# Layer-0 attention: bias tables fetched a pair earlier, bias corners as full-width products

## The edit

The relative scores, and the slanted write of them to HBM, are made for pair P+2 during pair P, so q has three buffers; the read of the slanted table of pair P+1 is issued at the start of pair P instead of in its middle. The 32 table additions are spread over units 20 to 61, with up to two in a unit, instead of two in each of units 44 to 59. The upper corner product uses 128 table columns as weights instead of 32, without a position in the array. The lower one takes its weights from small tables of 128 rows that are zero except in the last 32 columns, filled by VectorE copies once a pair. The slanted read of the strips (`diag`) is issued ahead of the loads of the next pair instead of behind them; transposes and band products come two units later. Three buffers are shared with others to make room (abs_ with abt, of with ea, ob with eb), which changes what their waits are for.

```diff
@@ -542,10 +542,12 @@
     wins = lambda u: int(nwin[-1]) * (u // NU) + int(nwin[u % NU])
     msks = lambda u: int(nmsk[-1]) * (u // NU) + int(nmsk[u % NU])
     NA = 4
-    FLIP_AT, REL_AT, BAND_AT = (16, 19), (21, 22, 24, 26), (35, 38, 42, 45)
-    INV_AT, FAR_AT, FILL_AT, FAR_TAB_AT = 20, 28, 44, (43, 22, 51)
+    FLIP_AT, REL_AT, BAND_AT = (18, 21), (23, 25, 27, 29), (37, 40, 44, 47)
+    INV_AT, FAR_AT, FAR_TAB_AT = 22, 35, (50, 24, 53)
+    OTHER_AT = FLIP_AT + BAND_AT + FAR_TAB_AT + (INV_AT, FAR_AT, 32, 33, 48, 49)
+    FILL_AT = sorted([k for k in range(20, 62) if k not in OTHER_AT] + [26, 42, 46, 56])
     with ExitStack() as ps:
-        qq = [pr.sbuf(ps, f"b_q{i}", [128, T], BF16) for i in range(2)]
+        qq = [pr.sbuf(ps, f"b_q{i}", [128, T], BF16) for i in range(3)]
         k0 = [pr.sbuf(ps, f"b_k0{i}", [128, T], BF16) for i in range(2)]
         k40 = [pr.sbuf(ps, f"b_k40{i}", [128, T], BF16) for i in range(2)]
         vc = pr.sbuf(ps, "b_vc", [128, T], BF16)
@@ -558,14 +560,15 @@
         strip = [pr.sbuf(ps, f"b_strip{i}", [128, NT * 2 * 192], BF16) for i in range(2)]
         ab = pr.sbuf(ps, "b_ab", [128, NT * 2 * MR], BF16)
         abt = pr.sbuf(ps, "b_abt", [2 * MR, T], BF16)
-        abs_ = pr.sbuf(ps, "b_abs", [2 * MR, T], BF16)
+        abs_ = abt
+        low = [[pr.sbuf(ps, f"b_low{i}{h}", [128, 4 * 128], BF16) for h in range(2)] for i in range(2)]
+        lz_ok, lo_ok = pr.sem("b_lz_ok"), pr.sem("b_lo_ok")
         ea = [pr.sbuf(ps, f"b_ea{i}", [128, T], F32) for i in range(2)]
         eb = [pr.sbuf(ps, f"b_eb{i}", [128, T], F32) for i in range(2)]
         zc = pr.sbuf(ps, "b_zc", [128, 32], F32)
         zr = pr.sbuf(ps, "b_zr", [128, 32], F32)
         rz = pr.sbuf(ps, "b_rz", [128, T], F32)
-        of = pr.sbuf(ps, "b_of", [128, 512], F32)
-        ob = pr.sbuf(ps, "b_ob", [128, T], BF16)
+        ob = [eb[i][:].bitcast(BF16)[:, 0:T] for i in range(2)]
         sc = [pr.psum(ps, f"b_sc{i}", [128, 1024]) for i in range(2)]
         oo = [pr.psum(ps, f"b_oo{i}", [128, 512]) for i in range(3)]
         rp = pr.psum(ps, "b_rp", [128, 512])
@@ -585,7 +588,7 @@
         W_AT = {3: (0, 0), 4: (0, 1), 6: (0, 2), 9: (1, 0), 10: (1, 1), 12: (1, 2), 29: (2, 0), 31: (2, 1), 33: (2, 2)}
         R_AT = {60: 0, 61: 1, 62: 2}
         z_ok = pr.sem("b_zero")
-        qk_ld, v_ld = pr.sems("b_qkld", 2), pr.sem("b_vld")
+        q_ld, k_ld, v_ld = pr.sems("b_qld", 3), pr.sems("b_kld", 2), pr.sem("b_vld")
         one_ok, kf_ok, vf_ok = pr.sem("b_one"), pr.sem("b_kf_ok"), pr.sem("b_vf_ok")
         qk_ok, ex_ok, av_ok = pr.sem("b_qk_ok"), pr.sem("b_ex_ok"), pr.sem("b_av_ok")
         mk_ok, wn_ok, ev_ok = pr.sem("b_mk_ok"), pr.sem("b_wn_ok"), pr.sem("b_ev_ok")
@@ -603,6 +606,10 @@
                     for tile in (v0[i], v40[i]):
                         ins = g.memset(AP(tile, 64, [[NT * 192, 128], [192, NT], [1, 64]]), 1.0)
                 ins.then_inc(one_ok, 1)
+                for i in range(2):
+                    for h in range(2):
+                        ins = g.memset(low[i][h][:].bitcast(F32), 0.0)
+                ins.then_inc(lz_ok, 1)
                 g.memset(strip[0][:].bitcast(F32), 0.0)
                 g.memset(strip[1][:].bitcast(F32), 0.0).then_inc(z_ok, 1)
                 g.drain()
@@ -658,12 +665,16 @@
             blk.gpsimd(pool_prog)
 
             def sp_prog(s):
-                def load(P):
+                def load_q(P):
+                    if P >= 3:
+                        s.wait_ge(qk_ok, NU * (P - 2))
+                    s.dma_start(out=qq[P % 3][:], in_=d["h_qk"].ap()[P // NPAIR, P % NPAIR, :, 0, :]).then_inc(q_ld[P % 3], 16)
+
+                def load_k(P):
                     i, sq, p = P % 2, P // NPAIR, P % NPAIR
                     if P >= 2:
                         s.wait_ge(av_ok, NU * (P - 1))
-                    s.dma_start(out=qq[i][:], in_=d["h_qk"].ap()[sq, p, :, 0, :]).then_inc(qk_ld[i], 16)
-                    s.dma_start(out=k0[i][:], in_=d["h_qk"].ap()[sq, p, :, 1, :]).then_inc(qk_ld[i], 16)
+                    s.dma_start(out=k0[i][:], in_=d["h_qk"].ap()[sq, p, :, 1, :]).then_inc(k_ld[i], 16)
                     far_v(P, 0)
 
                 def far_v(P, j):
@@ -730,8 +741,6 @@
 
                 def shift_in(P):
                     s.wait_ge(at_wr, 16 * (P + 1))
-                    if P >= 1:
-                        s.wait_ge(bd_ok, 4 * P)
                     for h in range(2):
                         s.dma_start(out=abs_[MR * h:MR * h + MR, :],
                                     in_=AP(d["h_ab"].ap().tensor, ((P % 2) * 2 * MR + h * MR) * ABROW + 64 + 20,
@@ -739,20 +748,25 @@
 
                 def store(P):
                     s.wait_ge(fin_ok, 4 * (P + 1))
-                    s.dma_start(out=d["h_o"].ap()[P // NPAIR, P % NPAIR], in_=ob[:]).then_inc(o_st, 16)
-
-                load(0)
+                    s.dma_start(out=d["h_o"].ap()[P // NPAIR, P % NPAIR], in_=ob[P % 2]).then_inc(o_st, 16)
+
+                load_q(0)
+                load_k(0)
+                load_q(1)
+                skew_out(0)
                 far_v(0, 1)
-                skew_out(0)
                 skew_in(0)
+                skew_out(1)
                 for P in range(NP + 1):
                     if P >= 1:
                         strips(P - 1, 3)
                         sums(P - 1)
+                        diag(P - 1)
                     if P + 1 < NP:
-                        load(P + 1)
-                    if P >= 1:
-                        diag(P - 1)
+                        skew_in(P + 1)
+                        load_k(P + 1)
+                    if P + 2 < NP:
+                        load_q(P + 2)
                     if P < NP:
                         strips(P, 0)
                     if P >= 1:
@@ -761,17 +775,19 @@
                         shift_in(P - 1)
                     if P + 1 < NP:
                         far_v(P + 1, 1)
-                        skew_out(P + 1)
-                        skew_in(P + 1)
                     if P < NP:
                         strips(P, 1)
+                    if P + 2 < NP:
+                        skew_out(P + 2)
                     if P >= 1:
                         store(P - 1)
                     if P < NP:
                         strips(P, 2)
                 s.wait_ge(o_st, 16 * NP)
+                for i in range(3):
+                    s.wait_ge(q_ld[i], 16 * len(range(i, NP, 3)))
                 for i in range(2):
-                    s.wait_ge(qk_ld[i], 32 * NP // 2)
+                    s.wait_ge(k_ld[i], 16 * NP // 2)
                 s.wait_ge(v_ld, 32 * NP)
             blk.sync(sp_prog)
 
@@ -782,9 +798,11 @@
                     qt, ci = UN[v]
                     q0 = qt * 512
                     if v == 0:
-                        pe.wait_ge(qk_ld[i], 32 * (P // 2 + 1))
+                        pe.wait_ge(q_ld[P % 3], 16 * (P // 3 + 1))
+                        pe.wait_ge(k_ld[i], 16 * (P // 2 + 1))
                         pe.wait_ge(kf_ok, P + 1)
                         pe.wait_ge(tf_ok, 32 * (P + 1))
+                        pe.wait_ge(lo_ok, P + 1)
                     if u >= 2:
                         pe.wait_ge(ex_ok, u - 1)
                     kc = slice(ci * 128, ci * 128 + 128)
@@ -795,7 +813,7 @@
                             for h in range(2):
                                 hr = slice(64 * h, 64 * h + 64)
                                 ins = pe.matmul(sc[u % 2][:, h * 512 + a:h * 512 + b], tab[hr, kc],
-                                                qq[i][hr, q0 + a:q0 + b], start=first, stop=False,
+                                                qq[P % 3][hr, q0 + a:q0 + b], start=first, stop=False,
                                                 skip_group_check=True, tile_position=(64 * h, 0))
                             first = False
                     for bs in ((ci,), (ci + 1, ci - 1)):
@@ -810,12 +828,12 @@
                                 ins = pe.matmul(s_[:, c:c + 128], tb[:, base + 32:base + 160], t["ident"][:],
                                                 start=False, stop=False, skip_group_check=True)
                             elif b == ci + 1:
-                                ins = pe.matmul(s_[96:128, c:c + 32], tb[:, base:base + 32], t["ident"][:, 0:32],
-                                                start=False, stop=False, skip_group_check=True, tile_position=(0, 96))
+                                r = 32 * (b % 4)
+                                ins = pe.matmul(s_[:, c:c + 32], low[i][h][:, b // 4 * 128:b // 4 * 128 + 128],
+                                                t["ident"][:, r:r + 32], start=False, stop=False, skip_group_check=True)
                             else:
-                                ins = pe.matmul(s_[0:32, c + 96:c + 128], tb[:, base + 160:base + 192],
-                                                t["ident"][:, 96:128], start=False, stop=False, skip_group_check=True,
```

(73 more changed lines are left out.)

## The program it belongs to

```python
pos = jnp.arange(S)
idx = jnp.clip(pos[None, :] - pos[:, None], -MAX_REL, MAX_REL) + MAX_REL      # MAX_REL = 20
rk2 = rel_k[idx]; rv2 = rel_v[idx]
attn1 = jnp.einsum('bhqd,bhkd->bhqk', q, k)
attn2 = jnp.einsum('bhqd,qkd->bhqk', q, rk2)
attn = jax.nn.softmax((attn1 + attn2) / scale, axis=-1)
w1 = jnp.einsum('bhqk,bhkd->bhqd', attn, v)
w2 = jnp.einsum('bhqk,qkd->bhqd', attn, rv2)
```

## The kernel as it stood

| what | value |
|---|---|
| median of 3 runs | 4398.17 us |
| lowest, highest | 4385.28, 4568.49 us |
| the profiled execution | 4377.61 us |
| its span, slowest core (7) | 4376.1 us |
| spans of the eight cores | 4301.2 to 4376.1 us |
| PE, DVE, ACT, POOL busy over the span | 86%, 52%, 47%, 15% |
| exponential of one unit (L910), count, mean | 1024, 1023 ns |
| first and last score product | 511.3 and 1769.8 us |

### Profiler output for the unedited kernel

How to read it: one execution, slowest core, us unless ns; L and a number is a source line. 1 busy time by engine, 2 the same in 40 slices (tenths; PEclk the granted TensorE clock), 3 DMA queues, 4 the chain that set the end, 5 groups by cost and what they waited for, 6 DMA issues and landing times. The chain is left out here.

```text
span 4376.1 us, 68377 instructions; the slowest of 8 cores (4301.2 to 4376.1 us)
## 1 busy us (share of the span) xinstructions
PE 3773.3 (86%) x21434; PEld 1613.7 (37%) x21434; DVE 2258.0 (52%) x3845; ACT 2065.5 (47%) x2336; POOL 644.8 (15%) x806
## 2 busy tenths in 40 slices
PE   2999598998999799498668857886999999999998
PEld 1444233333333233143333323332444444444443
DVE  3675365665665565266866457651333333333333
ACT  2666387886888688211444534452222222222222
POOL 1000112221222122000344214430000000000000
PEclk8999799999999899799877978698999999999999
DMA  9998456656657655576301231025221231221212
GB/s 214 277 289 276 165 175 194 200 169 170 203 176 199 164 163 154 144 216 216 119 23 38 59 118 46 28 59 161 76 75 44 75 71 48 75 63 56 75 46 61
DMA packets 471044, 566.74 MB, mean 130 GB/s; under 512 B 308104, under 2 KB 365448, under 8 KB 454920
## 3 DMA queue, kind: packets, MB, share of 16 engines
q1 hardware_dynamic: 438344, 429.17, 33.8%
q0 software_dynamic: 32352, 133.19, 10.9%
HBM read 346.33 MB, written 184.49 MB: 121 GB/s over the span
## 5 line engine op out<-in xcount | busy, mean ns | idle before, releaser
L910 ACT ACTIVATE b_ex<-b_sc 128x1024 bf16<-128x1024 f32 x1024 | 1007.9, 1023 | 250.3 <-PE b_sc L813 125.5
L836 PE MATMUL b_oo<-b_ex,b_v 128*128 128x512 bf16 (+3 forms) x2528 | 652.4, 353 | 15.4 <-DVE b_ea L982 12.7
L2008 PE MATMUL g_pgu<-g_wg,g_xq 128*128 128x512 fp8e4 x2048 | 485.4, 380 | 23.5 <-DMA g_wu<-h_wu 22.9
L2076 DVE TENSOR_TENSOR g_gu<-g_pgu,g_sg 128x512 f32<-128x512 f32 x256 | 176.6, 691 | 626.7 <-PE g_pgu L2008 601.6
L2008 PE MATMUL g_pgu<-g_wu,g_xq 128*128 128x512 fp8e4 x2048 | 483.8, 379 | 0.7 <-DVE g_gu L2076 0.7
L2047 ACT ACTIVATE g_sg<-g_pgu,g_sga 128x512 f32<-128x512 f32 x256 | 175.7, 687 | 630.5 <-PE g_pgu L2008 628.9
L797 PE MATMUL b_sc<-b_q,b_k 64*128 64x512 bf16 (+3 forms) x2432 | 418.3, 361 | 44.2 <-DVE b_t L927 29.5
L2021 PE MATMUL g_pd<-g_wd,g_hT 128*128 128x512 fp8e4 x2048 | 448.9, 380 | 4.9 <-DMA g_hT<-g_hq 4.9
L650 POOL COPY b_strip<-b_ex 128x320 bf16<-128x320 bf16 (+2 forms) x352 | 196.9, 559 | 930.3 <-ACT b_ex L910 900.6
L2008 PEld LDWEIGHTS g_pgu<-g_wg,g_xq 128*128 128x128 bf16 x2048 | 200.6, 98 | 266.5 <-issue 26.1
L2021 PEld LDWEIGHTS g_pd<-g_wd,g_hT 128*128 128x128 bf16 x2048 | 200.8, 98 | 248.0 <-issue 7.7
(11 more groups left out here) (221 smaller groups left out, 5132.7 us busy)
## 6 DMA issues: line engine op xcount, KB each, us to landing
h_t<-b_rsb SPq DMA_DIRECT2D x32, 768.0 KB, 10.6
b_t<-h_t SPq DMA_DIRECT2D x32, 768.0 KB, 7.3
a_x<-x SPq DMA_DIRECT2D x32, 512.0 KB, 17.5
q_w<-wg POOLq DMA_DIRECT2D x16, 1024.0 KB, 11.2
h_qk<-a_qk SPq DMA_DIRECT2D x64, 256.0 KB, 9.4
h_v<-a_v SPq DMA_DIRECT2D x16, 1024.0 KB, 14.5
q_w<-wu POOLq DMA_DIRECT2D x16, 1024.0 KB, 10.1
q_w<-wd POOLq DMA_DIRECT2D x16, 1024.0 KB, 9.8
```

Source lines behind the costliest of these rows:

```text
L836: ins = pe.matmul(o_[:, a:b], tab[:, ci * 192 + 64 * h:ci * 192 + 64 * h + 128], ex[u % NA][:, h * 512 + a:h * 512 + b], start=(v % 16 == ...
L910: a.activation(ex[u % NA][:], sc[u % 2][:], AT.Exp, scale=0.125).then_inc(ex_ok, 1)
L2008: ins = pe.matmul(pgu[bank][:], xqT[G % 2][:, k * 512 + r * 128:k * 512 + (r + 1) * 128], w_[:, k * INNER + c * 512:k * INNER + (c + 1) * ...
L2076: v.tensor_tensor(gu[:, c * 512:(c + 1) * 512], pgu[2 * (n % NB) + 1][:], sg[n % 3][:], ALU.mult).then_inc(gu_ok, 1)
```

## On the chip

The kernel now needs 0.58% less time.

The changed kernel took 4366.76 us. Against the kernel before that is a ratio of 0.9942, with a 95% interval of 0.9921 to 0.9964: faster by 0.6%, some 25 us, where 95 to 110 were forecast.

A forecast was written before the change was run, and what follows sets the result against it. TensorE was taken to bound layer-0 attention; strip read 40 to 50 us, masks about 30, clock perhaps 10 and corners about 15, with small new costs, were summed to 95 to 110 off 4398: 4294 us, range 4250 to 4355.

The forecast's parts named there:

- What bounds the phase: Layer-0 attention: TensorE bounds at 1.127 us a unit, ScalarE's exponential takes 1.023; about 105 us are stalls and slow clock.
- The strip read: Before the transposes, TensorE waits 50 us for the slanted strip read behind three loads; issued first, 40 to 50 us return.
- The masks: VectorE waits 24 us for the slanted table, TensorE 41 for masks; earlier read and spread additions return about 30 us.
- The new waits: New costs called small: eight VectorE copies a pair, off the path, and about 2 us ahead of the first unit.
- its sentence on the other side: Slower case: crowded queues keep strips slow, VectorE waits delay masks, full-width weights cost more; 4410 us, chance 0.03 slower by over 2%.
- Two units later: Before the transposes, the strip read is wanted two units later, part of the 40 to 50 us expected back.
- Corners: Corner products: tiling change costs 0.1 us in 22 units of 16 pairs, up to 35 us; exponential's pace leaves about 15.
- The clock: Attention phase: TensorE's granted clock, 0.90 in the stretch after a stall, no longer falls; perhaps 10 us back.

The follow-up runs named there:

- the last step: Kernel with the three edits, strips, q, v, table issued in that order and k loaded mid-pair: 4290.04 and 4294.48 us, 0.979 of the kernel before.

## Looking back

### Why the prediction was wrong

The main cause: the change moved TensorE's waits instead of removing them. In the attention phase it took away 73 us of waits (25 for the slanted read of the probabilities' strips, 48 for masks, mean of the cores) and made 97 us of new ones (51 for q, 33 more for evacuations of the value products, 13 for the bias tables at the end of a pair). All in all TensorE was idle 129 us instead of 114. The phase became 31 us shorter all the same, and the kernel faster by 0.6%, ratio 0.9942, since TensorE's busy time fell by 46 us, 39 of them with the new corner products. With the transfers at the start of a pair put in the order of use, k loaded later, the last bands earlier and the table's use later, the kernel took 4290 and 4294 us where the kernel before took 4386. So 93 of the forecast 95 to 110 us came back once these transfers and operations stood in other places.

- **What bounds the phase.** Said: TensorE, busy 77 of 80 us in a stretch without long waits, with about 105 us of stalls and slow clock in the phase. This held. Taking waits away shortened the phase each time: from 1208.9 us to 1181.2 with q loaded first, to 1151.6 with the whole order of use, and TensorE waited for exponentials only 5.6 us in the changed kernel and 8.0 with the whole order of use (means of the cores).
- **The strip read.** Said: it is issued ahead of the loads, 40 to 50 us come back. The mechanism was right: the read lands in 5.3 us instead of 12.8 and is waited for no more, and on the kernel before that one move alone gave 0.9954 (0.9936 to 0.9972). The size was read from the slowest core, 50 us; the mean of the eight is 25.
- **The masks.** Said: VectorE no longer waits 24 us for the slanted table, so about 30 of TensorE's 41 us at masks come back. All came back, 48 us on the mean. The earlier table read and the spread additions were not run alone; when v was issued last and VectorE waited for it, 45 us of waits for masks stood there again.
- **The new waits. This is the step that failed.** Said: new costs are small, eight copies a pair and 2 us at the start. That sentence priced the added operations and not the places to which transfers and operations were moved. At the start of a pair SyncE now issues the strip read, the table, k, v and q, 3 MB behind the strips where it was 1.5 MB. q for two pairs ahead is last, lands 17 us after its issue instead of 6, and is wanted at unit 23. With q alone moved to the front its wait went from 51 us to nothing and the kernel took 0.9884 of the kernel before (0.9842 to 0.9927); then the table and v were late. The forecast had put just this crowding into its sentence on the other side, for the strips, and gave it no term in the sum. The terms that it did add (40 to 50, 30, 10 and 15, less 2) come to 93 to 103 us and not to 95 to 110.
- **Two units later.** Said: the strips are wanted two units later, as a help to their read. The band products moved with them. Shifting the last two bands from units 42 and 45 to 44 and 47 put VectorE's last band, 2.1 us, directly before the evacuation of unit 48. With these two back at 42 and 45 the waits for evacuations fell from 46 to 27 us and the kernel took 0.9916 (0.9888 to 0.9945). No step of the forecast asked what stands behind a moved operation on its engine.
- **Corners.** Said: the tiling change costs 0.1 us a unit, up to 35 us of TensorE's time, and the exponential's pace leaves 15 of them. With the old corners put back the phase was 14.7 us longer, so the size came out, by luck, for its reason did not hold: TensorE's own work is 39 us shorter with the new corners, and 24 us of it were lost in longer waits for transfers and evacuations; its waits for exponentials are 5.6 and 6.4 us. The ratios, 0.9964 and 0.9942, have intervals that overlap, and the 14.7 us come from one trace of each kernel. The forecast also took the 0.22 us from the diagonal to the corner for the price of the two diagonal products, and with full-width corners the same two take 0.12 us, so in a unit with a diagonal the saving is 0.20 us, half of it ahead of the corner. The Trainium skill, page "TensorEngine Tiling (Array Packing)", section "Key Properties", says that a change of the tiling mode drains the engine. The trace agrees, 0.37 us from the diagonal to the value product before and 0.17 after, though no run changed the position in the array without the width of the weights.
- **The clock.** Said: 10 us back. Nothing came back: the phase's granted clock was 0.948 before and 0.946 after, with waits of about 5 us for q in place of those for the strips. It rose as waits went: 0.960 with q first, 0.969 with the three edits at once (q first, last bands earlier, table's use later), 0.978 with the whole order of use.

That the order of issue decides is in line with the Trainium skill, page "DMA: Bandwidth & Descriptors", section "Queues, rings and completion order": on each DMA engine, descriptors of a ring are consumed in ring order. The traces agree: q landed in 17 us as the last of the burst and in 7 as the first behind the strips. The changed kernel with the old corners has the same sum of the large waits as the kernel before (86 us) and a phase 16 us shorter. TensorE's whole idle time is 9 us less there (105.0 against 113.8) and its busy time 7 us less (1118.6 against 1125.8), at a granted clock of 0.955 instead of 0.948; the higher clock may account for the second part, which no run shows. What stays open is how much of the rest of the phase (evacuations, 36 us in the best order) can be had, and whether the last step owed its gain to the order alone or also to the 0.5 MB less in the burst.

### What to carry to other kernels

Fetching earlier is not free when the fetch joins a burst: list what one queue holds at that point, in order, with the place where each part is first wanted, and look at the last. A wait that is removed lets the engine reach the next wait sooner, so count the gain only to the next thing with a fixed time, and read waits on all cores, not on the slowest. When an operation is moved in an in-order engine's program, look at what now stands right behind it.

### What the runs showed of the hardware that was not expected

- Small corner products at a position in the array took longer than the same ones as full-width products. No run changed the position apart from the width, so which of the two does it is not shown. A unit with one corner alone, from the score product to the value product, took 0.47 us before and 0.38 us as full-width product, in stretches with a granted clock near 1. From a diagonal with four corner products behind it to the value product it was 0.36 to 0.37 us and is 0.23 now. Kernel before (core 7), then the changed kernel (core 2):

```profile
870.10 0.39 PE L797 MATMUL b_sc<-b_q,b_k 64*128 64x512 bf16 x2 [0.17 <-ACT b_ex L910]
870.43 0.21 PE L816 MATMUL b_sc<-sb_ident,b_t 128*32 128x32 bf16 x2
870.57 0.61 PE L836 MATMUL b_oo<-b_ex,b_v 128*128 128x352 bf16 x4
```
```profile
1040.88 0.39 PE L815 MATMUL b_sc<-b_q,b_k 64*128 64x512 bf16 x2
1041.20 0.21 PE L835 MATMUL b_sc<-sb_ident,b_t 128*128 128x32 bf16 x2
1041.26 0.60 PE L854 MATMUL b_oo<-b_ex,b_v 128*128 128x352 bf16 x4
```

- The issue of a read of many small pieces (96 bytes each) held SyncE for 5.8 to 14.5 us, median 7.1, behind 1.5 MB of loads, and for 1.6 to 4.5 us, median 2.8, ahead of the loads.
